# An adaLN block with a state-space layer on 8 cores: another order of TensorE's work in the step over head pairs

## The chip, the cores and the metric

The program runs on the 8 NeuronCores of one Trainium2 chip; each core takes 256 of the 2048 tokens and the cores don't talk to each other. The time is device microseconds of the slowest core. TensorE's clock is granted at 1.2 or at 2.4 GHz, which the profile gives as shares of full speed. Engines are named as in the profile: PE (TensorE matmuls), PEld (its weight loads), DVE (VectorE), ACT (ScalarE), POOL (GpSimd), SP (SyncE, which issues the DMAs here).

## What is computed

```python
x = L0_attn_x                                           # 1 x 2048 x 512
mod = (silu(c) @ wmod)                                  # six vectors of 512: sa, ca, ga, sb, cb, gb
ga = (2 * (ga >= 0) - 1) * maximum(abs(ga), 0.25)       # gb alike
h = layernorm(x) * (1 + ca) + sa
zxbca = h @ W_in.T                                      # x, z, b, c of 32 heads x 64, and a decay rate per head
# per head and token:  S = S * decay + x b^T ;  y = S c + x * D
y = y * silu(z)
y = (y - mean(y)) * rsqrt(var(y) + eps) * gamma + beta  # over 2048 channels
x = x + ga * (y @ W_out.T)
h = layernorm(x) * (1 + cb) + sb
x = x + gb * (gelu(h @ proj1.T + b1) @ proj2.T + b2)
```

## The kernel before, in words

**Tiling.** The recurrence is done in chunks of 128 tokens: a core has one chunk of halo (the tokens ahead of its own) and two chunks of its own. Heads go in 16 pairs of 128 channels. Large products are done in fp32r as three products (high by high, high by low, low by high), so each weight block of 128x512 is split by ACT into its high part (`split_high`, L560) and by POOL into the low part (`split_low`, L479, one `tensor_tensor` with two operands in SBUF). A pair has one block of four such pieces, B, X, C and Z.

**Stages.** The first norm and the projections of pair 0; then 16 steps over pairs, `step(cur, nxt)`, in which every engine has a hand-written order that works on pair `cur` and projects pair `nxt = cur + 1`; then the variance of y, the residual row and the second norm; then the MLP in 16 groups.

**The step on PE.** Transposes of x and b of `cur` into tokens (L1350, L1351); scores b by c into banks 4 and 5 (L1363, tiles of 64 rows by 128 columns); B of `nxt`; the two state increments of `cur` (L1376, tiles of 128x64); dec times x, the within-chunk part of y, into bank 4 (L1383, tiles of 128x64); X of `nxt`; state by decayed c onto the same bank (L1393), which completes y; C, the halo's projection and Z of `nxt`; in step 11 (`GA_AT`) one row sum for the vector ga (L1407); last the product of y with `w_out` into banks 6 and 7 (L1429, L1430, L1436), which waits for `y_hi` of ACT and `y_lo` of DVE of the same pair.

**The step on DVE.** `b_tok` (L995); dec by scores (L1000, one operand in a bank); `gamma_sum` of `nxt` (L964); the four state updates of `cur` (L1016, one operand in a bank); `beta_sum` (L968), `decay_args` (L977, four of 128x128) and `out_low` (L949) of `nxt`; y plus skip (L1031, one operand in a bank) and y by gate (L1035); `y_lo` (L1045); the halo's x and b by token (L957, L958); the gate's product (L985), which waits for ACT's tanh; then in steps 0 to 11 one part of a `late_mod` (L825, L828: the vectors ga, sb, cb, each the sum of four scaled 128x512 tiles), and in steps 11 to 14 one part of the gate vector (`gate_part`).

**The step on ACT.** `x_tok`, two `split_high`, columns of b, `o_hi` (L645), columns of x, `split_high`, columns of c (L638), `e_cum` (L699), then after y: `y_hi` (L704), the decay's exponential (L650), `y_sq` (L708), the fourth `split_high`, tanh of z (L655).

**The step on POOL.** Two `split_low` of block `cur + 2`; `c_dec` of `nxt` (L495), which waits for `cT` and `e_cum`; a third `split_low`; `y_sum` (L527, waits for y) and `yy_sum` (L529, waits for `y_sq`); the fourth `split_low`. SP loads the weight blocks, the cumulated decays and the `w_out` blocks behind these.

**After the last step.** PE adds up the means of y and y squared in bank 5 and finishes the out product; DVE copies the means to SBUF (L1111), squares the mean (L1114) and subtracts (L1115), all of 128x2; ACT takes the root (L748), DVE inverts it and makes the residual row (L1123, L1127), the second norm and its transposed columns (L1511 on PE) before the MLP. POOL meanwhile adds the beta row to both chunks of x (L519).

## Time and profile before

| | |
|---|---|
| time of the runs, us | median 284.66 (283.55 to 284.85) of 3 |
| the profiled execution, us | 282.54 |
| its span on the slowest core (core 2), us | 280.8; the eight cores 276.3 to 280.8 |
| busy on core 2, us | PE 266.4 (95%), PEld 235.5, DVE 211.5 (75%), POOL 171.0 (61%), ACT 150.0 (53%) |
| chain that ended last | PE 83%, DVE 8%, DMA 4%, issue 2% |
| mean DMA rate | 149 GB/s, 41.76 MB |

The span runs from the first to the last instruction on a core; the profiled execution is 1.7 us longer than the longest span. An instruction's record on PE includes its passage through the array, so successive matmuls overlap; the spacing of their starts is what they cost. On DVE and ACT records overlap by some 0.07 and 0.1 us.

### The profile page before, as it was taken

How to read it: one execution, taken by the hardware profiler on the slowest of the kernel's cores; microseconds unless marked ns; L12 is line 12 of the kernel's file. 1: busy time of each engine (PE TensorE's matmuls, PEld its weight loads, DVE VectorE, ACT ScalarE, POOL GpSimd, SP SyncE). 2: the span in 40 equal slices, each digit the busy share in tenths (PEclk: the TensorE clock that was granted, in tenths of full speed). 3: DMA queues.
4: the chain of work that ended last, by engine and by line, in shares of the span. 5: the costliest groups of instructions: out<-in, count | busy, mean ns of one | idle time of the engine just before them, and what ended most of it. 6: DMA issues, size and time to landing. Idle time of an engine off the chain costs nothing.

```text
span 280.8 us, 6172 instructions; the slowest of 8 cores (276.3 to 280.8 us)
## 1 busy us (share of the span) xinstructions
PE 266.4 (95%) x2068; PEld 235.5 (84%) x2068; DVE 211.5 (75%) x453; ACT 150.0 (53%) x334; POOL 171.0 (61%) x158
## 2 busy tenths in 40 slices
PE   6879999999999999999999999999989799999990
PEld 6456898989989899898998998989967699988980
DVE  5727688878988779798788898877967955685833
ACT  4425655565456565555564654746482347676520
POOL 7017598595785956968759569396598025534230
PEclk9986999999999999999999999999999979999998
DMA  7999438948446976555774654657517302575002
GB/s 151 194 348 292 113 99 196 284 158 210 128 105 166 225 192 178 83 162 179 222 190 112 175 156 86 213 125 137 123 43 139 75 0 77 158 209 155 5 6 81
DMA packets 15253, 41.76 MB, mean 149 GB/s; under 512 B 1840, under 2 KB 6128, under 8 KB 12912
## 3 DMA queue, kind: packets, MB, share of 16 engines
q1 hardware_dynamic: 15216, 41.30, 56.9%
q8 instruction: 19, 0.31, 0.4%
q14 instruction: 18, 0.15, 0.2%
HBM read 40.74 MB, written 0.56 MB: 147 GB/s over the span
## 4 chain that ended last, share of the span: by engine, by line
PE 83%; DVE 8%; DMA 4%; issue 2%; SPq 1%; ACT 1%; DVEq 0%; ACTq 0%
PE bank L1184 17%; PE bank L1186 15%; PE bank L1185 15%; PE bank L1363 4%; DMA w_mod_sb<-w_mod_dram 4%; PE bank L1429 3%; PE bank L1558 3%; PE bank L1436 3%; PE bank L1553 3%; PE bank L1555 3%; PE bank L1430 3%; PE bank L1393 2%; PE bank L1383 2%; PE bank L1376 2%; PE bank L1350 1%
## 5 line engine op out<-in xcount | busy, mean ns | idle before, releaser
L479 POOL TENSOR_TENSOR w_lo<-w_raw,w_hi 128x512 fp32r<-128x512 f32 x84 | 118.5, 1426 | 35.1 <-ACT w_hi L560 33.9
L1184 PE MATMUL bank<-hT_hi,w_hi 128*128 128x256 f32 x312 | 92.6, 297 | 0.0
L1186 PE MATMUL bank<-hT_hi,w_lo 128*128 128x256 f32 x312 | 88.3, 283 | 0.0
L1185 PE MATMUL bank<-hT_lo,w_hi 128*128 128x256 f32 x312 | 88.3, 283 | 0.0
L1184 PEld LDWEIGHTS bank<-hT_hi,w_hi 128*128 128x128 f32 x312 | 59.7, 191 | 5.0 <-issue 2.6
L1185 PEld LDWEIGHTS bank<-hT_lo,w_hi 128*128 128x128 f32 x312 | 59.6, 191 | 0.6
L1186 PEld LDWEIGHTS bank<-hT_hi,w_lo 128*128 128x128 f32 x312 | 59.5, 191 | 0.0
L560 ACT CAST w_hi<-w_raw 128x512 fp32r<-128x512 f32 x96 | 58.3, 618 | 1.6 <-PE bank L1558 1.3
L495 POOL TENSOR_TENSOR c_dec<-cT,e_cum 128x256 f32<-128x256 f32 x16 | 13.8, 862 | 46.1 <-ACT cT L638 44.8
L968 DVE SCALAR_TENSOR_TENSOR wb_sum<-o_raw,col,wb_sum 128x512 f32<-128x512 f32 x16 | 21.9, 1370 | 0.5
L844 DVE TENSOR_TENSOR w_lo<-w_raw,w_hi 128x512 fp32r<-128x512 f32 x12 | 14.5, 1205 | 8.4 <-ACT w_hi L560 8.4
L1184 PE MATMUL bank<-w_hi,hT_hi 128*128 128x256 f32 x64 | 18.3, 285 | 0.0
L1186 PE MATMUL bank<-w_hi,hT_lo 128*128 128x256 f32 x64 | 18.1, 284 | 0.0
L1185 PE MATMUL bank<-w_lo,hT_hi 128*128 128x256 f32 x64 | 18.1, 283 | 0.0
L977 DVE SCALAR_TENSOR_TENSOR dec<-cum_b,cum_s,causal 128x128 f32<-128x128 f32 x60 | 18.0, 357 | 0.0
L625 ACT COPY bT<-bank 128x256 f32<-128x256 f32 x16 | 6.0, 373 | 20.9 <-PE bank L1186 20.9
L964 DVE SCALAR_TENSOR_TENSOR wg_sum<-o_raw,col,wg_sum 128x512 f32<-128x512 f32 x16 | 16.5, 1034 | 0.0
L1191 PE MATMUL bank<-ident,ones 128*128 128x128 f32 x90 | 14.4, 331 | 2.1 <-POOL causal L465 2.1
L1191 PEld LDWEIGHTS bank<-ident,ones 128*128 128x128 f32 x90 | 13.8, 244 | 2.1 <-POOL causal L465 2.1
L1045 DVE TENSOR_TENSOR y_lo<-y_raw,y_hi 128x256 fp32r<-128x256 f32 x16 | 9.5, 594 | 8.0 <-ACT y_hi L704 8.0
L767 ACT ACTIVATE y_raw<-bank,col 128x256 f32<-128x256 f32 x16 | 7.6, 474 | 14.6 <-PE bank L1186 12.2
L529 POOL TENSOR_TENSOR yy_sum<-yy_sum,y_sq 128x256 f32<-128x256 f32 x15 | 15.0, 1002 | 0.0
(198 smaller groups left out, 556.9 us busy)
## 6 DMA issues: line engine op xcount, KB each, us to landing
w_raw<-w_blocks_dram SPq DMA_DIRECT2D x14, 1024.0 KB, 5.9
w_raw<-w_blocks_dram SPq DMA_DIRECT2D x16, 512.0 KB, 5.2
o_raw<-w_out_dram SPq DMA_DIRECT2D x16, 256.0 KB, 5.8
w_mod_sb<-w_mod_dram SPq DMA_DIRECT2D x4, 1024.0 KB, 10.4
cum_b<-cum_rows_scratch SPq DMA_DIRECT2D x30, 128.0 KB, 7.9
w_mod_sb<-w_mod_dram SPq DMA_DIRECT2D x8, 256.0 KB, 9.3
w_raw<-w_blocks_dram SPq DMA_DIRECT2D x8, 256.0 KB, 8.0
xin<-x_dram SPq DMA_DIRECT2D x3, 256.0 KB, 4.5
```

The source lines that it names most:

```text
L479: nc.gpsimd.tensor_tensor(w_lo[m % 2][:, part], w_raw[m % 2][:, part], w_hi[m % 2][:, part].bitcast(F32), ALU.subtract).then_inc(wlo_pool, 1)
L495: nc.gpsimd.tensor_tensor(c_dec[i][:], cT[i][:], e_cum[i][:], ALU.mult).then_inc(cdec_ready, 1)
L529: nc.gpsimd.tensor_tensor(yy_sum[:], yy_sum[:], y_sq[i][:], ALU.add).then_inc(ystats_done, 1)
L560: nc.scalar.copy(w_hi[m % 2][:, part], w_raw[m % 2][:, part]).then_inc(whi_ready, 1)
L844: nc.vector.tensor_tensor(w_lo[m % 2][:, part], w_raw[m % 2][:, part], w_hi[m % 2][:, part].bitcast(F32), ALU.subtract).then_inc(wlo_dve, 1)
L964: nc.vector.scalar_tensor_tensor(wg_sum[:], o_raw[n % 2][:], col[:, COL_GAMMA + n:COL_GAMMA + n + 1], wg_sum[:], ALU.mult, ALU.add).then_i ...
L968: nc.vector.scalar_tensor_tensor(wb_sum[:], o_raw[n % 2][:], col[:, COL_BETA + n:COL_BETA + n + 1], wb_sum[:], ALU.mult, ALU.add).then_inc ...
L977: ins = nc.vector.scalar_tensor_tensor(dec[i][:, a, part], row_of(a, part), cum_s[:, c, 2 * n + a:2 * n + a + 1], causal[:], ALU.subtract, ...
L1184: nc.tensor.matmul(bank, lhsT=hi_l, rhs=hi_r, start=start, stop=False)
L1185: nc.tensor.matmul(bank, lhsT=hi_l, rhs=lo_r, start=False, stop=False)
L1186: return nc.tensor.matmul(bank, lhsT=lo_l, rhs=hi_r, start=False, stop=stop)
L1191: nc.tensor.matmul(bank[:, 0:P], lhsT=ones[:], rhs=ident[:], start=True, stop=True)
```

## The change

Pair `nxt`'s scores move to the middle of the step, right behind dec times x and the state increments of `cur`; y of `cur` is completed behind the halo's projection, ahead of Z, in the upper half of bank 3; the out product of pair u is done in step u + 1, between B and X, and the last step does two. On DVE the four state updates move behind `beta_sum`, `decay_args` and `out_low`. The halo by token goes from DVE to ACT (three instructions, behind `e_cum`). The rows sb and cb are made by PE in the last step (`late_row`: four fp32 matmuls of 512 columns, each on 32 columns of the array) and copied by ACT; DVE keeps ga (steps 0 to 3) and gb. ga's row sum moves from step 11 to step 5, into bank 0, and its first gate part goes ahead of y on DVE. gb's weights are loaded behind the last step. One of two beta additions goes from POOL to DVE. The mean alone is copied to SBUF; its square and the variance read the bank.

```diff
-GA_AT, GB_AT = 3 * KT - 1, 2 * KT + 1
+GA_AT, GB_AT = KT + 1, 2 * KT + 1
@@ SP
-                if cur in (KT, 2 * KT):
-                    load_mod(GA + cur // KT + 1)
+                if cur == KT:
+                    load_mod(CB)
...
+            load_mod(GB)                      # behind the last step
@@ POOL, last step
-                    for c in range(OC):
-                        pool.wait_ge(x_loaded[c + 1], 16)
-                        nc.gpsimd.tensor_tensor(x_beta[:, c, :], x_beta[:, c, :], wb_sum[:], ALU.add)...
+                    nc.gpsimd.tensor_tensor(x_beta[:, 1, :], x_beta[:, 1, :], wb_sum[:], ALU.add)...
@@ ACT
+            def halo_by_token(n):
+                act.wait_ge(halo_psum, n + 1)
+                since(act, dstate_psum, n - 1)
+                nc.scalar.copy(x_halo[i][:], ps[2][:, P:2 * P]).then_inc(xhalo_ready, 1)
+                for a in range(2):
+                    head = slice(HD * a, HD * (a + 1))
+                    ins = nc.scalar.activation(b_halo[i][:, head], ps[2][:, head], ACT.Copy,
+                                               scale=w_end[:, 0, 2 * n + a:2 * n + a + 1])
+                ins.then_inc(bhalo_ready, 1)
...
+                if nxt is None:
+                    act.wait_ge(mod_psum, SB + 1)
+                    nc.scalar.copy(mod_sum[SB], ps[0][:]).then_inc(row_act_ready, 1)
                 split_high(m, 2)
                 if nxt is None:
                     split_high(m, 3)
+                    act.wait_ge(mod_psum, CB + 1)
+                    nc.scalar.copy(mod_sum[CB], ps[2][:]).then_inc(row_act_ready, 1)
                     fetch_table(ACT.Sqrt)
...
                     ins.then_inc(ecum_ready, 1)
+                    halo_by_token(nxt)
                 act.wait_ge(y_ready, cur + 1)
@@ DVE, step
                 if nxt is not None:
                     gamma_sum(nxt)
+                if nxt is not None:
+                    beta_sum(nxt)
+                    dve.wait_ge(cum_loaded[nxt % 2], cum_loads(nxt))
+                    decay_args(nxt, lambda a, part: cum_b[nxt % 2][:, a, part])
+                    out_low(nxt)
                 if cur is not None:
                     ...                       # the four state updates
-                if nxt is not None:
-                    beta_sum(nxt)
-                    ...                       # decay_args, out_low
+                if cur == GA_AT:
+                    dve.wait_ge(mod_psum, GA + 1)
+                    gate_part(0, gate_a, ps[0], 0)
                 ...                           # y plus skip, y by gate
+                    if 1 <= u - GA_AT < KT:
+                        gate_part(u - GA_AT, gate_a, None, 0)
+                    if u < KT:
+                        late_mod(GA, u)
                 ...                           # y_lo
                 if nxt is not None:
-                    halo_by_token(nxt)
                     gate_product(nxt)
-                ...                           # gate parts and late_mod at the step's end
@@ DVE, behind the last step
+            nc.vector.tensor_tensor(x_beta[:, 0, :], x_beta[:, 0, :], wb_sum[:], ALU.add)...
             dve.wait_ge(ystat_psum, 1)
-            nc.vector.tensor_copy(yst[:], ps[5][:, 0:4 * OC]...)
-            link(nc.vector.tensor_tensor(yv[:, 3, :], mean, mean, ALU.mult))
-            nc.vector.tensor_tensor(yv[:, 2, :], meansq, yv[:, 3, :], ALU.subtract)...
-            link(nc.vector.tensor_scalar(yv[:, 0, :], yv[:, 2, :], EPS, None, ALU.add))
+            nc.vector.tensor_copy(yst[:, :, 0], stats[:, :, 0])...     # stats: a view of bank 5
+            link(nc.vector.tensor_tensor(yv[:, 3, :], yst[:, :, 0], stats[:, :, 0], ALU.mult))
+            nc.vector.scalar_tensor_tensor(yv[:, 0, :], stats[:, :, 2], EPS, yv[:, 3, :], ALU.add, ALU.subtract)...
@@ PE, the new order of a step
+                (transposes of cur; wait for y_skip of cur - 1)
+                if u == 0: scores(0)
+                project(B_, nxt, 0, bT_psum)
+                if nxt is None: late_row(SB, ps[0])
+                if u > 0: out_product(u - 1)
+                project(X_, nxt, 1, xT_psum)
+                project(C_, nxt, 0, cT_psum)
+                pe.wait_ge(mixed_ready, 2 * (u + 1))
+                (dec times x of cur into bank 3, then its two state increments)
+                scores(nxt)
+                project_halo(nxt)
+                if nxt is None: late_row(CB, ps[2])
+                pe.wait_ge(state_step, 4 * (u + 1))
+                pe.wait_ge(cdec_ready, u + 1)
+                (state by decayed c: y of cur complete)
+                project(Z_, nxt, 1, zT_psum)
+                if cur == GA_AT: (row sum of ga into bank 0)
+                if nxt is None: (sums and means as before, then) out_product(u)
```

## Rows read from the trace of the kernel before

**Rows 1.** Timeline, PE, transposes: start us, us, engine, line, operation, tiles.
```profile
36.11 0.27 PE L1350 MATMUL bank<-ident,xT 128*128 128x128 f32 x1
...
47.82 0.30 PE L1350 MATMUL bank<-ident,xT 128*128 128x128 f32 x1
...
138.01 0.27 PE L1350 MATMUL bank<-ident,xT 128*128 128x128 f32 x1
...
149.20 0.27 PE L1350 MATMUL bank<-ident,xT 128*128 128x128 f32 x1
...
206.20 0.27 PE L1350 MATMUL bank<-ident,xT 128*128 128x128 f32 x1
```

**Rows 2.** Timeline, PEld, around the increments of a step; [idle before <-releaser].
```profile
140.37 0.19 PEld L1186 LDWEIGHTS bank<-hT_hi,w_lo 128*128 128x128 f32 x1
140.70 0.20 PEld L1376 LDWEIGHTS bank<-x_halo,b_halo 128*64 128x64 f32 x4
...
141.52 0.19 PEld L1184 LDWEIGHTS bank<-hT_hi,w_hi 128*128 128x128 f32 x1 [0.17 <-issue]
```

**Rows 3.** Windows, PE: C, halo, Z; out product. us, busy (x), clock, DMA, GB/s.
```profile
143.41:147.81 4.40, 4.40 (x39) 1.00 0.81 206
147.81:149.20 1.39, 1.39 (x8) 1.00 0.60 221
```

**Rows 4.** Timeline, DVE, a step in the middle.
```profile
141.20 0.59 DVE L1016 SCALAR_TENSOR_TENSOR state<-state_in,end_decay,bank 64x64 f32<-64x64 f32 x2 [0.43 <-PE bank L1376]
...
143.63 1.13 DVE L977 SCALAR_TENSOR_TENSOR dec<-cum_b,cum_s,causal 128x128 f32<-128x128 f32 x4
144.68 0.74 DVE L949 SCALAR_TENSOR_TENSOR o_lo<-o_raw,col,o_hi 128x512 fp32r<-128x512 f32 x1
...
145.97 0.43 DVE L1035 SCALAR_TENSOR_TENSOR y_raw<-y_raw,gate 128x256 f32<-128x256 f32 x1
...
148.50 0.42 DVE L985 SCALAR_TENSOR_TENSOR gate<-gate,bank 128x256 f32<-128x256 f32 x1 [0.70 <-ACT gate L655]
```

**Rows 5.** Timeline, DVE, the start of the steps.
```profile
34.70 0.73 DVE L949 SCALAR_TENSOR_TENSOR o_lo<-o_raw,col,o_hi 128x512 fp32r<-128x512 f32 x1
...
36.73 0.42 DVE L985 SCALAR_TENSOR_TENSOR gate<-gate,bank 128x256 f32<-128x256 f32 x1 [0.90 <-ACT gate L655]
...
37.97 1.10 DVE L964 SCALAR_TENSOR_TENSOR wg_sum<-o_raw,col,wg_sum 128x512 f32<-128x512 f32 x1
...
40.56 1.46 DVE L968 SCALAR_TENSOR_TENSOR wb_sum<-o_raw,col,wb_sum 128x512 f32<-128x512 f32 x1
41.94 1.38 DVE L977 SCALAR_TENSOR_TENSOR dec<-cum_b,cum_s,causal 128x128 f32<-128x128 f32 x1
```

**Rows 6.** Timeline, DVE, the last step and the variance of y.
```profile
210.07 0.48 DVE L1031 SCALAR_TENSOR_TENSOR y_raw<-xT,col,bank 128x256 f32<-128x256 f32 x1 [0.81 <-PE bank L1393]
...
214.13 1.18 DVE L1114 TENSOR_TENSOR yv<-yst 128x2 f32<-128x2 f32 x1
```

**Rows 7.** Timeline, PE: ga's row sum, the last L1393, a row by column tiles.
```profile
170.20 1.02 PE L1407 MATMUL bank<-e_hT,ones 128*128 128x512 f32 x2
...
209.32 0.38 PE L1393 MATMUL bank<-c_dec,state 128*128 128x128 f32 x1 [0.47 <-DVE state L1016]
...
16.85 1.45 PE L1199 MATMUL bank<-w_mod_sb,cc_wide 128*32 128x256 f32 x12
```

**Rows 8.** Timeline, POOL, the start of the steps.
```profile
33.94 2.10 POOL L495 TENSOR_TENSOR c_dec<-cT,e_cum 128x256 f32<-128x256 f32 x1 [2.00 <-ACT cT L638]
...
37.22 1.30 POOL L479 TENSOR_TENSOR w_lo<-w_raw,w_hi 128x512 fp32r<-128x512 f32 x1
...
41.42 1.76 POOL L479 TENSOR_TENSOR w_lo<-w_raw,w_hi 128x512 fp32r<-128x512 f32 x1
```

**Rows 9.** Timeline, ACT, a step in the middle.
```profile
147.28 0.40 ACT L708 ACTIVATE y_sq<-y_raw 128x256 f32<-128x256 f32 x1
```

**Rows 10.** Windows, PE, at the second norm; columns as in rows 3.
```profile
224.00:226.00 2.00, 1.78 (x9) 0.59 0.00 0
```

More of the change, by code:

```diff
@@ L1047, in step @@
                 if nxt is not None:
-                    halo_by_token(nxt)
                     gate_product(nxt)
-                if cur is not None and 0 <= cur - GA_AT < KT:
-                    if cur == GA_AT:
-                        dve.wait_ge(mod_psum, GA + 1)
-                    gate_part(cur - GA_AT, gate_a, ps[5], 0)
-                if cur is not None and cur < KT * (GB - GA):
-                    late_mod(GA + cur // KT, cur % KT)
             def carried():
@@ new lines, in late_row, with scores @@
+            def late_row(v, bank):
+                pe.wait_ge(wmod_loaded[v % 2], 16 * (v // 2))
+                for k in range(KT):
+                    ins = nc.tensor.matmul(bank[k * HEADS:(k + 1) * HEADS, :], lhsT=cc_wide[:, k, :],
+                                           rhs=w_mod_sb[v % 2][:, k, :], start=True, stop=True, skip_group_check=True)
+                ins.then_inc(mod_psum, 1)
+            def scores(n):
+                pe.wait_ge(cT_ready, n + 1)
+                since(pe, mixed_ready, 2 * n)
+                for c in range(OC):
+                    part = slice(c * P, (c + 1) * P)
+                    for a in range(2):
+                        head = slice(HD * a, HD * (a + 1))
+                        ins = nc.tensor.matmul(ps[4 + a][:, part], lhsT=bT[n % 2][head, part], rhs=cT[n % 2][head, part],
+                                               start=True, stop=True)
+                ins.then_inc(scores_psum, 1)
@@ new lines, in out_product @@
+            def out_product(n):
+                i, last = n % 2, n == PAIRS - 1
+                pe.wait_ge(yhi_ready, n + 1)
+                pe.wait_ge(ohi_ready, n + 1)
+                pe.wait_ge(olo_ready, n + 1)
+                if n == 0:
+                    pe.wait_ge(cols_ready, 2)
+                for c in range(OC):
+                    part = slice(c * P, (c + 1) * P)
+                    nc.tensor.matmul(ps[6 + c][:], lhsT=y_hi[i][:, part], rhs=o_hi[i][:], start=n == 0, stop=False)
+                    nc.tensor.matmul(ps[6 + c][:], lhsT=y_hi[i][:, part], rhs=o_lo[i][:], start=False, stop=False)
+                    if last and c == 0:
+                        pe.wait_ge(ysq_ready, PAIRS)
+                        y_means(None, y_sq[i], False).then_inc(ystat_psum, 1)
+                pe.wait_ge(ylo_ready, n + 1)
+                for c in range(OC):
+                    part = slice(c * P, (c + 1) * P)
+                    ins = nc.tensor.matmul(ps[6 + c][:], lhsT=y_lo[i][:, part], rhs=o_hi[i][:], start=False, stop=False)
+                    if last:
+                        pe.wait_ge(mrow_ready, 1)
+                        nc.tensor.matmul(ps[6 + c][:], lhsT=minus_means[:, part], rhs=wg_sum[:], start=False,
+                                         stop=True).then_inc(shifted_psum, 1)
+                ins.then_inc(out_psum, 1)
@@ new lines, in step @@
+            def step(cur, nxt):
+                u, i = cur, cur % 2
+                chunks = [slice(c * P, (c + 1) * P) for c in range(OC)]
+                pe.wait_ge(xT_ready, u + 1)
+                pe.wait_ge(bT_ready, u + 1)
+                pe.wait_ge(xhalo_ready, u + 1)
+                pe.wait_ge(bhalo_ready, u + 1)
+                since(pe, y_skip, u)
+                for part in chunks:
+                    nc.tensor.transpose(ps[2][:, part], xT[i][:, part], ident[:])
+                nc.tensor.transpose(ps[3][:, 0:P], bT[i][:, 0:P], ident[:]).then_inc(tok_psum, 1)
+                if u == 0:
+                    pe.wait_ge(decay_arg, 1)
+                    pe.wait_ge(ecum_ready, 1)
+                    scores(0)
@@ L1366, in step @@
                 if nxt is not None:
                     since(pe, cT_ready, nxt)
+                    since(pe, gate_step, int(u > GA_AT))
                     project(B_, nxt, 0, bT_psum)
-                if cur is not None:
-                    pe.wait_ge(btok_ready, u + 1)
-                    pe.wait_ge(xtok_ready, u + 1)
-                    for c, (b, x_by) in enumerate(((b_halo[i][:], x_halo[i][:]), (b_tok[i][:], x_tok[i][:, 0, :]))):
-                        for a in range(2):
-                            head = slice(HD * a, HD * (a + 1))
-                            ins = nc.tensor.matmul(ps[3][head, P * (c + 1) + HD * a:P * (c + 1) + HD * (a + 1)],
-                                                   lhsT=b[:, head], rhs=x_by[:, head], start=True, stop=True)
-                    ins.then_inc(dstate_psum, 1)
-                    pe.wait_ge(mixed_ready, 2 * (u + 1))
-                    for c, part in enumerate(chunks):
-                        for a in range(2):
-                            head = slice(HD * a, HD * (a + 1))
-                            nc.tensor.matmul(ps[4][head, part], lhsT=x_tok[i][:, c, head], rhs=dec[i][:, a, part],
-                                             start=c == 0, stop=False, skip_group_check=True)
@@ L1385, in step @@
+                if nxt is None:
+                    pe.wait_ge(cT_ready, PAIRS)
+                    late_row(SB, ps[0])
+                if u > 0:
+                    out_product(u - 1)
                 if nxt is not None:
```

137 lines of the change are left out of this document (53 added, 84 removed).

## The prediction

> **What bounds the kernel now.** I read the views in this order: the page's busy times and its chain of waits, PE's timeline at one mark per step, PEld's timeline at the edges of the short products, and then DVE, ACT and POOL against each other. PE is busy for 95% of the span and holds 83% of the chain, so first its own step. The transposes L1350 begin each step: a plain step in the middle takes 149.20 - 138.01 = 11.19 us, step 0 takes 47.82 - 36.11 = 11.71, and steps 1 to 14 together 206.20 - 47.82 = 158.38, that is 14 x 11.19 plus 1.7 [rows 1]. The reader should see that nothing waits long in there, and that what is lost lies at the edges of the small tiles. Ahead of the increments the loads are 140.70 - 140.37 = 0.33 apart, and behind dec times x the next product waits 0.17 for "issue" [rows 2], while long products run without a hole at clock 1.00 (36 matmuls of C, halo and Z in 4.40, 0.122 each; six of the out product in 1.39) [rows 3]. So one island of small tiles costs about 0.4, and a step has two (scores; increments with dec times x).
>
> **PE's own step in the new order.** The same matmuls stay. The two islands become one with a change of tile shape inside (128x64, then 64x128): one way in and one way out of two go, the inner change comes. I take 0.2 saved per step, between 0 (the inner change costs as much as both) and 0.4 (it is free); 0.2 because the way in [rows 2] is a change of shape of the same kind. PE alone would then need 10.99 per step. The Trainium skill, "TensorEngine Tiling (Array Packing)", section Key Properties, says that a change of tiling mode drains the engine; by that rule the inner change pays as well, which is the 0.2 and not the 0.4.
>
> **What the new order makes of DVE.** This decides. Before, y of a pair was complete in the middle of PE's step and DVE's passes over weights came between; now y is complete just ahead of Z, and everything that the next y needs on DVE lies behind this one, in one ring. I walk it, from the end of y by gate (Y = 145.97 + 0.43 = 146.40) to the next.
> - Y to the gate's product, through ACT's y_hi, decay, y_sq, split and tanh: 148.50 - 146.40 = 2.10 [rows 4]. The order on ACT there is unchanged; the halo's three instructions come ahead of y_hi, where ACT waits for y anyway (each is smaller than the 0.40 of y_sq [rows 9]).
> - Gate, b_tok, two dec by scores, to gamma_sum's start: 37.97 - 36.73 = 1.24 [rows 5].
> - gamma_sum, beta_sum, four decay_args, out_low, undisturbed: two passes of 0.73 with 0.07 overlap [rows 5], 144.68 - 143.63 = 1.05 for the four, 0.77 [rows 4]: 3.14.
> - four state updates, two groups of 0.59 [rows 4]: 1.22.
> - PE takes up state by c 0.05 later, y plus skip starts 210.07 - 209.32 = 0.75 after it [rows 6, 7], and it and the gate take 0.48 + 0.43 with 0.04 between: 0.95.
> Sum 2.10 + 1.24 + 3.14 + 1.22 + 0.05 + 0.75 + 0.95 = 9.45, under PE's 10.99: undisturbed, the ring would not bind.
>
> **It is disturbed by POOL.** A DVE pass with two operands in SBUF and a POOL pass do not run together. gamma_sum at 37.97 ends 0.55 behind POOL's split of 37.22 (39.07 and 38.52); beta_sum ends at 42.02; POOL's split of 41.42 ends 1.16 after that, at 43.18; the first decay_args, started at 41.94, ends 0.14 later, at 43.32 [rows 5, 8]. So where both queues are full they take turns, and each turn of POOL between two DVE passes costs DVE about 1.0. Where is POOL in the new ring? y_sum goes behind Y, yy_sum waits for y_sq, which ends 1.28 behind Y [rows 4, 9]; yy_sum (counted at 0.7), then three splits, the fourth of this block and the first two of the next, 1.3 each [rows 8], fill the time from Y + 2.1 to Y + 5.9 and longer if held. gamma_sum starts at Y + 2.10 + 1.24 = 3.34, as the first split ends. Then: gamma_sum to 3.91, split to 5.07, beta_sum to 5.62, split to 6.78, first decay_args to 6.92, three more and out_low undisturbed to state's start at 8.41, where 3.34 + 3.14 = 6.48 would have been right. The ring is 9.45 + 1.93 = **11.4 us**, over PE's 10.99 and over the 11.19 of before. Before, the states lay between gamma_sum and beta_sum, and a split went beside them for nothing, since they read a bank. The row that speaks against turns is POOL's c_dec of 33.94: it was held until out_low of 34.70 had ended (36.04 against 35.43) though it had started 0.76 before it [rows 5, 8]: a DVE that was not held itself kept the port over two passes. I take turns, as gamma_sum here does meet a split in flight. The Trainium skill, "SBUF — State Buffer", section Who interferes with whom, says that the one that issues first gets the shared port for the whole instruction and the other waits; by that rule POOL's waiting splits go in turn, the ring is 11.4, and c_dec of 33.94 is an exception to it.
>
> **The sum, against the execution's own 282.54.**
> - Step 0: POOL has five splits in a row there. The first decay_args ends at 43.32 as before [rows 5]; three more (0.79), out_low 0.77, states 1.22 give 46.1, with one more turn of POOL 47.3; I take 46.7. State by c (about 0.5) and Z (12 x 0.122 [rows 3]) bring step 1 to 48.7 against 47.82: +0.9.
> - Steps 1 to 14: 14 x 11.4 = 159.6. In step 5 DVE waits for ga's row sum, which PE does behind Z, before it may do y: 0.5 + 1.46 + 1.02 [rows 3, 7] + a pass of 0.7, instead of 0.75: +2.9, and the ring carries all of it. 162.5 against 158.4: +4.1. (Before, the row sum cost PE about 0.9, which is in the 158.4.) late_mod and gate parts, now behind y in steps 0 to 3 and 6 to 8, hide in the 2.10; if they push yy_sum, up to 0.2 in each. What DVE no longer does (eight passes for sb and cb, the halo) was not in the ring, so it gives nothing back.
> - Step 15: transposes to state by c took 209.32 - 206.20 = 3.1 [rows 1, 7]. Now 0.3 transposes, late_row 0.9 to 1.5, out product 1.39 [rows 3], dec and increments 0.8, edges 0.5, states 1.22 + 0.3: 5.5. For late_row the twelve half-wide records that took 1.45 beside each other stand [rows 7]; one behind another four matmuls would be 3.4. The second late_row hides behind the states. +2.4.
> - Variance: L1114 took 1.18 [rows 6], L1115 the same, held by POOL's beta additions; with an operand in a bank they take some 0.2, as DVE's other reads of a bank aren't stretched: -2.0, of which the beta addition ahead of them on DVE gives back 0.2 (to 0.7): -1.8.
> - PE's clock was at 0.59 at the second norm after PE had run out of fillers [rows 10]; with the norm 1.8 earlier the fillers nearly reach: -0.5, between 0 and -1.6.
> Together 0.9 + 4.1 + 2.4 - 1.8 - 0.5 = **+5.1**: 287.6 for an execution like the profiled one. The median of the runs is 284.66, 2.1 above it, so I forecast **289.8**.
>
> **The rivals.**
> - DVE keeps the port, as against c_dec of 33.94, and PE binds at 10.99. It decides from the point where POOL's first split ends before gamma_sum starts; my margin there is 0.02. Step 0 +0.3; 14 x 10.99 = 153.9 and 2.6 for step 5 (row sum, DVE's late y ahead of the transposes): -1.9; the rest as above +0.1: 283.2, a gain of 0.5%; with the inner edge free (0.2 x 14) 280.4. Chance 0.20.
> - The same, but the edges aren't saved (11.19): 286.0. That the change doesn't do what it says. Chance 0.10.
> - out_low comes behind c_dec as well: c_dec's inputs are ready about Y + 7.7, out_low starts at about 7.6. Then 0.6 more per step: 298.2. Chance 0.07.
> - The forecast, 286.5 to 294 with the ring between 11.2 and 11.7: chance 0.63.
>
> **How the numbers follow.** Likeliest 289.8. The range goes down to the first rival and up to a ring of 11.7: 282.5 to 294.5. About 0.5% (1.4 us) is what a measurement can tell from no change. Faster: most of the first rival, 0.18. Same: the rest of it, the second, and the low end of the forecast, 0.17. Slower: 0.65.
>
> **What would show it.** The mark L1350 should come every 11.4, with PE idle ahead of L1393 by 0.3 or 0.4 in each step and the wait put down to DVE's state; gamma_sum and beta_sum longer than 1.0 with POOL's splits between; step 5 some 2.9 longer. If L1393 never waits and the mark comes every 11.0, the ring is wrong. L1114 near 0.2 shows the variance right. Wrong in size it would be if the ring's POOL turns are one or three instead of two, 1.0 each.

## The result, and the profile after

| | before | after |
|---|---|---|
| time of the runs on the same chip, us | median 284.75 (283.55 to 285.43) of 4 | median 297.61 (296.06 to 298.02) of 4 |
| ratio | | 1.0457, 95% interval 1.0419 to 1.0494 |
| the profiled execution, us | 282.54 | 297.25 |
| its span on the slowest core | 280.8 (core 2) | 295.2 (core 1) |
| first L1350 / L1408 to that of step 15 | 170.1 (169.9 to 170.1 on eight cores) | 184.1 (183.0 to 184.8) |

The change makes the kernel 4.6% slower. The forecast was 289.8 with a range up to 294.5: the sign is right, the time lies 3 us outside. The page of after, slowest core (busy times; the chain by engine; one group, with its idle time):

```profile
PE 269.8 (91%) x2084; PEld 239.7 (81%) x2084; DVE 215.6 (73%) x413; ACT 161.8 (55%) x384; POOL 171.4 (58%) x157
...
PE 36%; DVE 34%; issue 14%; ACT 6%; DMA 3%; SPq 3%; POOL 1%; DVEq 1%; ACTq 0%; POOLq 0%
...
L1456 PEld LDWEIGHTS bank<-c_dec,state 128*128 128x128 f32 x64 | 9.2, 207 | 14.9 <-DVE state L1034 14.9
```

PE's share of the chain fell from 83% to 36%, and 14.9 us of PE's weight loads' idle time stand ahead of state by c (L1456, before L1393), put down to DVE's state update. That is the wait which the forecast named. How it comes step by step is in PE's timeline at the transposes (L1408), against [rows 1]:

```profile
35.20 0.41 PE L1408 MATMUL bank<-ident,xT 128*128 128x128 f32 x2
49.75 0.38 PE L1408 MATMUL bank<-ident,xT 128*128 128x128 f32 x2
...
72.09 0.38 PE L1408 MATMUL bank<-ident,xT 128*128 128x128 f32 x2
83.46 0.38 PE L1408 MATMUL bank<-ident,xT 128*128 128x128 f32 x2
95.45 0.38 PE L1408 MATMUL bank<-ident,xT 128*128 128x128 f32 x2
109.79 0.41 PE L1408 MATMUL bank<-ident,xT 128*128 128x128 f32 x2 [1.39 <-DVE y_raw L1047]
124.83 0.38 PE L1408 MATMUL bank<-ident,xT 128*128 128x128 f32 x2
135.81 0.38 PE L1408 MATMUL bank<-ident,xT 128*128 128x128 f32 x2
147.75 0.38 PE L1408 MATMUL bank<-ident,xT 128*128 128x128 f32 x2
...
219.32 0.38 PE L1408 MATMUL bank<-ident,xT 128*128 128x128 f32 x2
```

Step 3 takes 83.46 - 72.09 = 11.37, step 8 takes 147.75 - 135.81 = 11.94, and so do those behind it; step 0 takes 14.55, step 5 14.34, step 6 15.04. The account of the two profiled executions (core 1 after, core 2 before), with the forecast beside it:

| stretch | before | after | difference | forecast |
|---|---|---|---|---|
| start to step 0 | 36.11 | 35.20 | -0.9 | 0 |
| step 0 | 11.71 | 14.55 | +2.8 | +0.9 |
| steps 1 to 14 | 158.38 | 169.57 | +11.2 | +4.1 |
| step 15 to the first MLP product | 24.84 | 24.52 | -0.3 | +0.1 |
| MLP to the end | 49.70 | 51.39 | +1.7 | 0 |
| sum | | | +14.5 | +5.1 |

The two kinds of plain step show on DVE (step 3's ring, then step 9's): sums over weights (L977, L981), decay_args (L990), out_low (L971), up to the states.

```profile
75.09 0.75 DVE L977 SCALAR_TENSOR_TENSOR wg_sum<-o_raw,col,wg_sum 128x512 f32<-128x512 f32 x1
75.76 1.79 DVE L981 SCALAR_TENSOR_TENSOR wb_sum<-o_raw,col,wb_sum 128x512 f32<-128x512 f32 x1
77.47 2.16 DVE L990 SCALAR_TENSOR_TENSOR dec<-cum_b,cum_s,causal 128x128 f32<-128x128 f32 x4
79.55 0.74 DVE L971 SCALAR_TENSOR_TENSOR o_lo<-o_raw,col,o_hi 128x512 fp32r<-128x512 f32 x1
...
150.75 1.86 DVE L977 SCALAR_TENSOR_TENSOR wg_sum<-o_raw,col,wg_sum 128x512 f32<-128x512 f32 x1
152.53 1.77 DVE L981 SCALAR_TENSOR_TENSOR wb_sum<-o_raw,col,wb_sum 128x512 f32<-128x512 f32 x1
154.23 1.12 DVE L990 SCALAR_TENSOR_TENSOR dec<-cum_b,cum_s,causal 128x128 f32<-128x128 f32 x4
155.28 1.22 DVE L971 SCALAR_TENSOR_TENSOR o_lo<-o_raw,col,o_hi 128x512 fp32r<-128x512 f32 x1
```

The same stretches on POOL (three splits in one row, then c_dec):

```profile
73.89 4.80 POOL L483 TENSOR_TENSOR w_lo<-w_raw,w_hi 128x512 fp32r<-128x512 f32 x3
79.56 1.33 POOL L499 TENSOR_TENSOR c_dec<-cT,e_cum 128x256 f32<-128x256 f32 x1 [0.87 <-ACT cT L640]
...
149.51 4.25 POOL L483 TENSOR_TENSOR w_lo<-w_raw,w_hi 128x512 fp32r<-128x512 f32 x3
155.21 0.75 POOL L499 TENSOR_TENSOR c_dec<-cT,e_cum 128x256 f32<-128x256 f32 x1 [1.45 <-ACT cT L640]
```

In both, two passes of DVE are longer by about 1.1 each: two turns of POOL, the forecast's number. In the first they are beta_sum (L981) and the first decay_args, in the second gamma_sum (L977) and beta_sum. In the first, out_low is issued 0.01 ahead of c_dec and takes 0.74 (c_dec is held, 1.33); in the second c_dec is 0.07 ahead, takes its undisturbed 0.75, and out_low takes 1.22. That order makes 0.48 of the 0.57 between 11.37 and 11.94.

Steps 0, 5 and 6, on PE (windows: busy of each engine, then granted clock, DMA share, GB/s):

```profile
46.00:48.00 2.00, 1.71 (x8) 1.72 (x9) 0.69 (x2) 0.00 (x0) 0.00 (x0) 0.54 0.78 201
...
119.00:121.00 2.00, 0.07 (x1) 0.00 (x0) 1.93 (x5) 0.78 (x3) 0.38 (x1) 1.00 0.44 131
121.00:123.00 2.00, 1.63 (x7) 1.63 (x8) 0.66 (x3) 0.00 (x0) 0.00 (x0) 0.56 0.52 135
...
257.00:265.00 8.00, 8.00 (x50) 7.47 (x49) 5.21 (x8) 4.78 (x10) 3.87 (x3) 0.81 0.65 192
```

PE's timeline at state by c, in step 0 and in step 9:

```profile
46.29 1.22 PE L1456 MATMUL bank<-c_dec,state 128*128 128x128 f32 x4 [2.33 <-DVE state L1034]
...
157.69 0.71 PE L1456 MATMUL bank<-c_dec,state 128*128 128x128 f32 x4 [0.68 <-DVE state L1034]
```

DVE's timeline in steps 0, 5 and 6, and at the variance:

```profile
39.75 4.69 DVE L990 SCALAR_TENSOR_TENSOR dec<-cum_b,cum_s,causal 128x128 f32<-128x128 f32 x4
...
108.44 0.69 DVE L888 TENSOR_SCALAR gate_a<-bank 128x512 f32<-128x512 f32 x1 [3.10 <-PE bank L1465]
...
116.89 2.64 DVE L990 SCALAR_TENSOR_TENSOR dec<-cum_b,cum_s,causal 128x128 f32<-128x128 f32 x4
...
227.38 1.76 DVE L1124 TENSOR_TENSOR xin<-xin,wb_sum 128x512 f32<-128x512 f32 x1
229.37 0.16 DVE L1127 COPY yst<-bank 128x2 f32<-128x2 f32 x1 [0.24 <-PE bank L1348]
229.57 0.16 DVE L1129 TENSOR_TENSOR yv<-yst,bank 128x2 f32<-128x2 f32 x1
```

In step 0 the decay_args take 4.69 instead of 1.05: every one meets a POOL pass. PE waits 2.33 for the states, and behind that wait its clock is at 1.2 GHz (0.54), so that state by c takes 1.22 instead of 0.71 and the 12 matmuls of Z go at half speed. In step 5 DVE waits 3.10 for ga's row. In step 6 the decay_args meet two passes more (2.64), PE has run dry again and its clock falls again (0.56). In the MLP the clock stood at 0.81 from 257 to 265, while PE was busy throughout; this held core 0 and core 1 up by 1.7 us (44.7 from the first product to the last, 43.0 on four other cores, 43.8 on the remaining two). In its MLP no other kernel here loses more than 0.3 us.

### The profile page after: what moved, and what is told of

The parts are those of the page before. It is cut to its first block, busy times and chain, and to the rows that moved or that the text cites. A ratio compares the mean times of both kernels' runs of the same rounds, so it can differ in the third digit from the quotient of the medians.

```text
span 295.2 us, 6220 instructions; the slowest of 8 cores (292.2 to 295.2 us)
## 1 busy us (share of the span) xinstructions
PE 269.8 (91%) x2084; PEld 239.7 (81%) x2084; DVE 215.6 (73%) x413; ACT 161.8 (55%) x384; POOL 171.4 (58%) x157
## 4 chain that ended last, share of the span: by engine, by line
PE 36%; DVE 34%; issue 14%; ACT 6%; DMA 3%; SPq 3%; POOL 1%; DVEq 1%; ACTq 0%; POOLq 0%
DVE dec L990 8%; DVE wb_sum L981 6%; PE bank L1198 5%; PE bank L1199 5%; PE bank L1200 5%; DVE o_lo L971 4%; DVE state L1034 4%; PE bank L1456 4%; DMA w_raw<-w_blocks_dram 3%; DVE dec L1013 3%; ACT w_hi L562 3%; PE bank L1594 3%; PE bank L1599 3%; PE bank L1596 3%; DVE y_raw L1047 2%
## 5 line engine op out<-in xcount | busy, mean ns | idle before, releaser
L1198 PEld LDWEIGHTS bank<-hT_hi,w_hi 128*128 128x128 f32 x312 | 61.6, 197 | 2.5 <-ACT w_hi L562 1.1
L529 POOL TENSOR_TENSOR y_sum<-y_sum,y_raw 128x256 f32<-128x256 f32 x15 | 13.4, 897 | 32.9 <-DVE y_raw L1051 32.9
L981 DVE SCALAR_TENSOR_TENSOR wb_sum<-o_raw,col,wb_sum 128x512 f32<-128x512 f32 x16 | 27.4, 1714 | 0.0
L990 DVE SCALAR_TENSOR_TENSOR dec<-cum_b,cum_s,causal 128x128 f32<-128x128 f32 x60 | 25.1, 476 | 0.0
L977 DVE SCALAR_TENSOR_TENSOR wg_sum<-o_raw,col,wg_sum 128x512 f32<-128x512 f32 x16 | 24.5, 1534 | 0.0
L1456 PE MATMUL bank<-c_dec,state 128*128 128x128 f32 x64 | 12.2, 318 | 11.4 <-DVE state L1034 11.1
L724 ACT CAST y_hi<-y_raw 128x256 fp32r<-128x256 f32 x16 | 6.5, 406 | 27.7 <-DVE y_raw L1051 27.7
L1456 PEld LDWEIGHTS bank<-c_dec,state 128*128 128x128 f32 x64 | 9.2, 207 | 14.9 <-DVE state L1034 14.9
L659 ACT COPY x_halo<-bank 128x128 f32<-128x128 f32 x16 | 4.2, 265 | 29.6 <-PE bank L1200 29.6
L1047 DVE SCALAR_TENSOR_TENSOR y_raw<-xT,col,bank 128x256 f32<-128x256 f32 x16 | 7.7, 480 | 14.1 <-PE bank L1456 14.1
```

Of the source, the lines that this page charges most:

```text
L977: nc.vector.scalar_tensor_tensor(wg_sum[:], o_raw[n % 2][:], col[:, COL_GAMMA + n:COL_GAMMA + n + 1], wg_sum[:], ALU.mult, ALU.add).then_i ...
L981: nc.vector.scalar_tensor_tensor(wb_sum[:], o_raw[n % 2][:], col[:, COL_BETA + n:COL_BETA + n + 1], wb_sum[:], ALU.mult, ALU.add).then_inc ...
L990: ins = nc.vector.scalar_tensor_tensor(dec[i][:, a, part], row_of(a, part), cum_s[:, c, 2 * n + a:2 * n + a + 1], causal[:], ALU.subtract, ...
L1047: nc.vector.scalar_tensor_tensor(y_raw[i][:], xT[i][:], col[:, COL_SKIP + u:COL_SKIP + u + 1], ps[3][:, OWN:2 * OWN], ALU.mult, ALU.add).t ...
L1198: nc.tensor.matmul(bank, lhsT=hi_l, rhs=hi_r, start=start, stop=False)
L1456: ins = nc.tensor.matmul(ps[3][:, OWN + c * P:OWN + (c + 1) * P], lhsT=state[i][:, c, :], rhs=c_dec[i][:, part], start=False, stop=True, s ...
```

## The experiments

Theory: what DVE does between y and the next y is a ring, and POOL's passes lengthen it by the turns that they take with DVE's passes of two SBUF operands; PE alone would need 10.99. Rivals: the ring is too long by its own order, or PE's new order costs the time; ga's row alone costs it; and, once turns are to be taken away, that the two engines' passes simply add up, so that a turn saved comes back elsewhere. Below, "marks" are the periods of the transposes.

**POOL's splits cut short, after and before.**

```diff
-                part = slice(piece * E, (piece + 1) * E)
+                part = slice(piece * E, piece * E + (E if m < 2 else E // 8))
```

On the changed kernel:

> The changed kernel with POOL's splits of blocks 2 and on cut to 64 of 512 columns (the low parts of the other columns stay those of blocks 0 and 1, so the output is left wrong). Theory 1 (the ring on DVE binds because POOL's splits and c_dec take turns with DVE's passes over weights): each turn shrinks from about 1.1 us to about 0.2, the ring falls to about 9.8 and PE binds again, L1408 every 11.0 us in steps 1 to 4 and 7 to 14 instead of 11.4 and 11.9; step 0 keeps most of its 13 to 14.5, as four of its splits are of block 1; S0 to S15 falls from 184 to about 169, the time from 297.6 to 283 (281 to 286). Theory 2 (the ring is too long by its own order, or PE's new order costs the time): the marks stay within 0.2 of 11.4 and 11.9 and the time stays over 294.

On the kernel before:

> The kernel before with POOL's splits of blocks 2 and on cut to 64 of 512 columns (the low parts of the other columns stay those of blocks 0 and 1, so the output is left wrong). Theory 1 (before, PE alone sets the step, 11.19, and the new order of the matmuls saves 0.2 of it, as 10.99 with narrow splits says): L1350 stays at 11.19 in the plain steps; only the variance and the beta additions could gain, up to 1.0; ratio 0.995 to 1.000. Theory 2 (before, the shared port sets 11.19): the mark falls under 11.1, ratio under 0.992.

Measured: 0.9914 (0.9886 to 0.9942) and 0.9848 (0.9805 to 0.9891) of the kernel before. PE's timeline of the first, one step:

```profile
148.68 0.38 PE L1408 MATMUL bank<-ident,xT 128*128 128x128 f32 x2
159.67 0.38 PE L1408 MATMUL bank<-ident,xT 128*128 128x128 f32 x2
```

and of the second:

```profile
136.44 0.38 PE L1350 MATMUL bank<-ident,xT 128*128 128x128 f32 x2
147.64 0.38 PE L1350 MATMUL bank<-ident,xT 128*128 128x128 f32 x2
```

With POOL out of the way the changed kernel's mark is 10.99 on all cores in 13 of the 14 steps behind step 0, and step 5 takes 13.39; the time from step 0 to step 15 falls from 183.8 (mean of the cores) to 166.7. So PE's order doesn't cost the time and DVE's ring is shorter than 10.99 by itself: only POOL's passes make it bind. Step 0 fell to 10.46, further than expected, since three of the six splits of that stretch are of block 2 and so narrow, and the decay_args meet less. Before, the plain mark stays at 11.19: there PE alone sets it, and the new order of the matmuls saves 11.19 - 10.99 = 0.20 a step. The ratio 0.985 of that kernel is more than expected: it gains 1.2 between step 0 and step 15 (168.75 against 170.0, in step 0 and the two or three steps of 11.5) and 1.9 in the variance stage (from the copy of the means to the reciprocal 1.18 instead of 3.07), together 3.1 of some 4.1; the rest is open.

**c_dec held back.**

```diff
                 if nxt is not None:
+                    pool.wait_ge(state_step, 4 * cur + 1)
                     decayed_c(nxt)
```

> The changed kernel with POOL's c_dec of the next pair made to wait for the first state update of this step, so that it can't go ahead of DVE's out_low. Theory 1 (the mark is 11.93 and not 11.37 in steps where c_dec issues 0.07 ahead of out_low and holds it from 0.74 to 1.22 us): L1408 every 11.4 in steps 1 to 4 and 7 to 14, none at 11.9; S0 to S15 falls from 184 by 5 to 7 (step 0 and step 6 lose the turns of c_dec and of the split behind it as well), the time to 1.020 to 1.028 of before, from 1.046. Theory 2 (11.93 has another cause, PE's or the weights' loads): the mark stays at 11.9 in steps 8 to 14, ratio over 1.04.

Measured: 1.0166 (1.0117 to 1.0214), 288.87 us. Steps 8 to 14 take 11.45 on every core instead of 11.93, steps 1 to 4 11.4 to 11.5, step 0 11.6; step 0 to step 15 174.9 in the mean, less by 8.9. The gain is larger than expected, as step 0 and step 6 (12.05) lose their extra turns too. Theory 1 holds: whether c_dec goes ahead of out_low is what makes a step 11.4 or 11.9. DVE's out_low in one step of it:

```profile
164.67 0.74 DVE L972 SCALAR_TENSOR_TENSOR o_lo<-o_raw,col,o_hi 128x512 fp32r<-128x512 f32 x1
```

c_dec comes at 165.68, beside the states, and takes 0.73.

**ga's row ahead of state by c.** PE's row sum moves from behind Z to the place where PE waits for the states.

```diff
+                if cur == GA_AT:
+
+                    pe.wait_ge(modsum_step, KT)
+                    pe.wait_ge(cT_ready, nxt + 1)
+                    nc.tensor.matmul(ps[0][:], lhsT=ones[:], rhs=mod_sum[GA], start=True, stop=True).then_inc(mod_psum, 1)
                 pe.wait_ge(state_step, 4 * (u + 1))
...
-                if cur == GA_AT:
-
-                    pe.wait_ge(modsum_step, KT)
-                    nc.tensor.matmul(ps[0][:], lhsT=ones[:], rhs=mod_sum[GA], start=True, stop=True).then_inc(mod_psum, 1)
```

> The changed kernel with PE's row sum of ga (step 5) moved from behind Z to ahead of state by c, where PE waits for DVE's states anyway, so that DVE's pass over it lies in the 0.8 us between the states and y. Theory 1 (step 5 is 14.3 and step 6 13.6 to 15.0 because y of step 5 waits 3.0 for that row, and step 6 then meets one POOL turn more and a PE clock at 1.2 GHz behind PE's long wait): step 5 and 6 fall to 11.9 each, no stretch of steps 1 to 14 has a granted clock under 0.95, S0 to S15 falls by 4.5 (4 to 5.5), time 293. Theory 2 (PE's 0.9 us for the row sum stand in the ring either way): step 5 falls to 12.8 only, time 294.5 to 295.

Measured: 1.0368 (1.0315 to 1.0421). Step 5 takes 11.9, step 6 12.1 on seven cores (13.2 on core 0), the eight cores' mean from step 0 to step 15 falls from 183.8 to 179.9: 4.0, at the low end of what was expected. In steps 5 and 6 the clock stays up; in step 0 it still falls on some cores. In the medians the gain is smaller (0.9% of 283, 2.5 us); in the profiled execution the slowest core begins its steps at 38.66, the others at 33.6 to 37.5, which lies ahead of this edit. Whether that is all of the difference is open.

**out_low behind the states, alone and with ga's row moved.**

```diff
                     decay_args(nxt, lambda a, part: cum_b[nxt % 2][:, a, part])
-                    out_low(nxt)
...
+                if nxt is not None:
+                    out_low(nxt)
```

> The changed kernel with DVE's out_low moved from ahead of the four state updates to right behind them, beside PE's state by c. Theory 1 (everything ahead of the states on DVE is in the ring, out_low with 0.74 us, 1.22 where c_dec goes first): the states start 0.75 to 1.2 earlier; if out_low then ends before y can start, the mark comes every 11.0, if POOL's split of that time holds it, y starts up to 0.5 late and the mark comes every 11.2 to 11.3. Time 288 to 292. Theory 2 (the wait ahead of state by c isn't set by DVE's place of the states): the mark stays at 11.4 and 11.9, time 296 to 298.

> The changed kernel with both edits of the runs before: out_low behind the states, and the row sum of ga ahead of state by c. Theory 1 (they act at different places and add): steps alternate 10.99 and 11.55 as with out_low alone, steps 5 and 6 fall from 13.3 and 12.9 to the same pair, S0 to S15 from 173.9 to 170.5, ratio to before 1.000 to 1.005. Theory 2 (with out_low in the 0.8 us between the states and y, DVE's pass over ga's row no longer fits there): step 5 stays 0.7 longer, ratio over 1.005.

Measured: 1.0139 (1.0089 to 1.0190) and 1.0062 (1.0032 to 1.0092). Both steps that were offered as alternatives occur, in turn: 10.99, 11.55, 10.99, 11.57. DVE's decay_args and out_low of the first kernel in a short step, and its out_low in a long one:

```profile
136.84 1.61 DVE L990 SCALAR_TENSOR_TENSOR dec<-cum_b,cum_s,causal 128x128 f32<-128x128 f32 x4
...
139.61 0.75 DVE L971 SCALAR_TENSOR_TENSOR o_lo<-o_raw,col,o_hi 128x512 fp32r<-128x512 f32 x1
...
150.42 1.23 DVE L971 SCALAR_TENSOR_TENSOR o_lo<-o_raw,col,o_hi 128x512 fp32r<-128x512 f32 x1
```

and POOL's third split in the same steps:

```profile
138.26 1.33 POOL L483 TENSOR_TENSOR w_lo<-w_raw,w_hi 128x512 fp32r<-128x512 f32 x1
...
149.81 1.29 POOL L483 TENSOR_TENSOR w_lo<-w_raw,w_hi 128x512 fp32r<-128x512 f32 x1
```

The split that ended at 139.59 let the next out_low (139.61) through; the one that ended at 151.10 held it until 151.65. But the short step has its turn too: there c_dec (137.51) falls on the last decay_args, and the four take 1.61 instead of 1.13. From y to y both steps take 11.28 on DVE (141.34 to 152.62 in the long one), and the alternation is only in where the turn of 0.48 falls. With ga's row moved too, step 5 falls to 11.83 and step 6 to 10.99, but step 7 rises to 12.81 on five cores: there the same edit meets c_dec and a split at the last two decay_args (2.70 for the four). From step 0 to step 15 it takes 170.7 to 171.7, where 170.5 was expected.

**The third split held until out_low is done.**

```diff
                     decayed_c(nxt)
+                    pool.wait_ge(olo_ready, nxt + 1)
                 split_low(m, 2)
```

> The run beside it with one more wait: POOL's third split of a step waits for out_low, which it held from 0.75 to 1.23 us in every other step. Theory 1 (turns, each to be had back where the order is set by hand): L1408 every 11.0 in all steps, step 0 falls from 12.4 to 11.4 as that split no longer holds the last decay_args, S0 to S15 about 166; with the tail as in the runs before, the ratio is 0.987 to 0.992, under the kernel before. Theory 2 (POOL's and DVE's passes with two operands in SBUF add up to about 11.1 us a step, so a turn taken away here comes back elsewhere): the mean step stays at 11.25, ratio 1.000.

Measured: 1.0351 (1.0306 to 1.0396): 8.7 us worse than the same kernel without the wait. Step 0 does take 11.38, but the others take 11.9 to 12.05. DVE's y by gate in one step:

```profile
180.91 1.11 DVE L1053 SCALAR_TENSOR_TENSOR y_raw<-y_raw,gate 128x256 f32<-128x256 f32 x1
```

and POOL's third split there:

```profile
180.44 1.30 POOL L483 TENSOR_TENSOR w_lo<-w_raw,w_hi 128x512 fp32r<-128x512 f32 x1 [2.42 <-DVE o_lo L972]
```

Theory 1 fell here, and theory 2, which had 11.25 a step and a ratio of 1.000, didn't come out either. The split now begins behind out_low and lies over y by gate, which has two operands in SBUF as well and takes 1.11 instead of 0.43; y is the ring itself. So a turn of 0.69 came for the 0.48 of every other step, and c_dec, which fell on the decay_args in every other step, now does so in nearly every one (1.61 to 1.68 for the four): y comes every 11.95 instead of 11.28.

**The third split beside the states, c_dec behind it.** Is it the sum of the passes, or their place?

```diff
                 if nxt is not None:
-                    decayed_c(nxt)
+                    pool.wait_ge(state_step, 4 * cur + 1)
                 split_low(m, 2)
+                if nxt is not None:
+                    decayed_c(nxt)
```

with out_low behind the states and ga's row moved, as above.

> The changed kernel with out_low behind the states, the row sum of ga ahead of state by c, and on POOL the third split of a step put ahead of c_dec and made to wait for the first state update. Theory 1 (what counts is which DVE pass a POOL pass meets): the split then lies beside the four state updates, which read a bank; c_dec, which isn't wanted before the next step's state by c, follows beside y plus skip and ends about when y by gate starts; decay_args and out_low meet nothing. The ring is about 10.9, PE binds: L1408 every 11.0 in all steps but step 5 (11.8), step 0 at 11.0, S0 to S15 about 166, ratio to before 0.987 to 0.992. Theory 2 (the passes add up to about 11.1 us of the port a step, so that any order gives that back, as the wait for out_low did): steps at 11.3 or more, ratio 1.000 or over.

Measured: **0.9853 (0.9816 to 0.9890)**, 278.81 against 282.74 us: faster than both kernels. Marks 10.99 in every step but 0 (10.9) and 5 (11.83), on all cores; step 0 to step 15 165.6. DVE in one step, from the last states:

```profile
157.48 0.59 DVE L1035 SCALAR_TENSOR_TENSOR state<-state,e_cum,bank 64x64 f32<-64x64 f32 x2
158.10 0.94 DVE L973 SCALAR_TENSOR_TENSOR o_lo<-o_raw,col,o_hi 128x512 fp32r<-128x512 f32 x1
159.08 0.48 DVE L1050 SCALAR_TENSOR_TENSOR y_raw<-xT,col,bank 128x256 f32<-128x256 f32 x1
159.59 0.42 DVE L1054 SCALAR_TENSOR_TENSOR y_raw<-y_raw,gate 128x256 f32<-128x256 f32 x1
```

and POOL beside it:

```profile
157.20 1.29 POOL L483 TENSOR_TENSOR w_lo<-w_raw,w_hi 128x512 fp32r<-128x512 f32 x1 [1.86 <-DVE state L1035]
158.46 1.19 POOL L499 TENSOR_TENSOR c_dec<-cT,e_cum 128x256 f32<-128x256 f32 x1
```

The split runs beside the states and costs out_low 0.2; c_dec is the one that waits (1.19), and ends at 159.65, just behind the start of y by gate, which takes its undisturbed 0.42. Same passes, same engines: from step 0 to step 15 it takes 13.4 us less than with the split held for out_low (179.0), where only the places of the split and of c_dec differ. It is the place; how much each of the two moves gives by itself was not run. Against after (183.8) it is 18.3 less, of which the place of ga's row gave 4.0 by itself.

**The variance alone, on the kernel before** (the mean alone copied, its square and the variance from the bank, one beta addition on DVE, as in the change).

> The kernel before with only the variance part of the change (the mean of squares read from the bank, eps added in the same instruction, one of the two beta additions on DVE instead of POOL). Theory 1 (L1114 and L1115 were held by POOL's additions, 1.18 each instead of 0.16): from the copy of the mean to the reciprocal 0.8 us instead of 3.0, a gain of 2.2 and up to 0.6 more where PE's clock at the second norm stays up: 282.3 (281.7 to 282.8) against 284.7. Theory 2 (the beta addition on DVE is held by POOL's last split and comes ahead of the copy, so it gives most of it back): a gain under 1.2, time 283.5 to 284.7.

Measured: 0.9935 (0.9905 to 0.9965), a gain of 1.9 us. From the copy to the reciprocal 0.80 instead of 3.06, but the copy comes 8.36 behind the transposes of step 15 instead of 7.73. DVE of its slowest core:

```profile
212.38 1.77 DVE L1111 TENSOR_TENSOR xin<-xin,wb_sum 128x512 f32<-128x512 f32 x1
214.07 0.15 DVE L1114 COPY yst<-bank 128x2 f32<-128x2 f32 x1
```

Both theories are right in part: 2.26 gained, 0.63 given back by the beta addition, which POOL holds to 1.77. No core has a low clock at the second norm.

**DVE's states put back right behind gamma_sum**, with beta_sum, decay_args and out_low behind them, in the changed kernel.

> The changed kernel with DVE's states right behind gamma_sum, as in the kernel before, and beta_sum, the decay_args and out_low behind them. Theory 1 (in the new order of the matmuls the increments end only 7.4 us behind y, so what DVE does behind the states lies in the ring whole): states from y + 7.5, then 2.5 us of passes and a turn of POOL ahead of y: the mark comes every 12.5 to 13.2, S0 to S15 about 200, ratio 1.08 to 1.11. Theory 2 (the place of the states on DVE is itself what cost the time): ratio at or under 1.02.

Measured: 1.1004 (1.0927 to 1.1081). Six cores had a mean clock of 0.89 here (0.81 through most of the steps) and a mark of 13.13, two had 0.99 and 12.39, so only the latter are compared with the other kernels, and the ratio, which goes by the slowest core, holds more than the edit (core 7, PE):

```profile
86.38 0.41 PE L1408 MATMUL bank<-ident,xT 128*128 128x128 f32 x2 [1.22 <-DVE y_raw L1047]
98.77 0.41 PE L1408 MATMUL bank<-ident,xT 128*128 128x128 f32 x2 [1.22 <-DVE y_raw L1047]
```

PE waits 1.22 for y in each step. Even there this is 0.46 a step worse than the 11.93 of the change, and 186.2 from step 0 to step 15, 2.4 more than after. 200 was expected: the turn of POOL that I counted came (beta_sum takes 1.69 in every step), but the states start 6.76 behind y and not 7.5. The sign is that of theory 1, and the step lies just under its 12.5 to 13.2: with y at the end of PE's step the passes over weights do belong ahead of the states.

## Why the prediction was right and wrong

Against the kernel before, the profiled execution took 14.5 us more where 5.1 were forecast. The 9.4 between them are the steps of 11.9, with c_dec ahead of out_low (4.3), step 6 (3.6), step 0 (1.9) and the MLP (1.7), less 2.1 that the start, steps 1 and 7 and the stretch from step 15 to the MLP gave back.

- **The bound moves from PE to a ring on DVE: right.** Walked as forecast: gate's product at y + 2.10 (149.55 - 147.45), gamma_sum at y + 3.30 (3.34), and undisturbed it would not bind, as the kernel with narrow splits shows.
- **PE alone 10.99, 0.20 saved: right**, 10.99 against 11.19 with POOL cut short in both kernels. The change of tile shape within the merged island costs nearly as much as one way in or out: the starts are 0.15 apart there, and 0.21 and 0.20 at the island's two ends (narrow splits, changed kernel). The Trainium skill, "TensorEngine Tiling (Array Packing)", section Key Properties, says that a change of mode drains the engine. These runs agree: two small-tile islands made into one with a change inside save 0.20 and not 0.4.
- **Two turns of POOL, ring 11.4: right** in steps 2 and 3 (11.37, with PE waiting 0.32 ahead of state by c in step 3, as forecast) and, with c_dec held back, in all plain steps (11.4 to 11.5). The passes that meet them are those of the walk only in part: step 3 has them on beta_sum and decay_args, as walked, but in steps 8 to 14, all but step 11, they fall on gamma_sum and beta_sum. The margin of 0.02 by which I had the first split end ahead of gamma_sum went the other way (in step 3 gamma_sum starts at 75.09 and that split ends at 75.19), and the turns came all the same.
- **"out_low comes behind c_dec as well" at a chance of 0.07: the step that failed.** I had c_dec's inputs ready "about Y + 7.7" and out_low at "about 7.6", 0.1 apart, and took the order that this gave as nearly sure, so all steps went in at 11.4. C_dec and out_low were issued at y + 7.76 and y + 7.75 in step 3, and at y + 7.76 and y + 7.83 in step 9, where the turn on gamma_sum had made out_low 0.08 later: a difference that no walk over rounded rows can settle. Eight of the fourteen steps took 0.55 more than 11.4 that way, 4.3 us in all; with c_dec held back the plain ones of them take 11.45, so nearly all of it is the order. That rival's 298.2 is within 1 us of the time that was measured, but this is luck: its mechanism holds in those steps only, and other terms made up the rest. The Trainium skill, "SBUF — State Buffer", section Who interferes with whom, says that the issue order decides who blocks. For these two passes the rows agree: out_low takes 1.22 when second by 0.07, and c_dec 1.33 when second by 0.01 (DVE's records overlap by some 0.07, so this is at the limit of what their starts can tell). Two other rows don't. C_dec of 33.94 in the kernel before [rows 5, 8] was issued 0.76 ahead of out_low and held all the same; and gamma_sum of step 9, issued at 150.75 and so 0.02 ahead of POOL's second split, was held until 0.55 behind that split's end (152.61):

```profile
150.77 1.29 POOL L483 TENSOR_TENSOR w_lo<-w_raw,w_hi 128x512 fp32r<-128x512 f32 x1
```

- **Step 0, +0.9 forecast, +2.8 measured: too low, and its walk wrong.** The states ended 46.23 - 35.20 = 11.03 behind the first transposes. My 46.7 was 46.7 - 36.11 = 10.59 behind them, so the walk accounts for 0.44 of the miss, and that it isn't more is luck. The first decay_args ended 5.93 behind the transposes and not 7.21, as the states no longer lie ahead of it; the other three took 3.31, where I had 0.79 and at most one turn of POOL: two splits and c_dec came between them. The rest, 1.5 on this core, is PE's clock: after a wait of 2.33, state by c and Z ran at 1.2 GHz. On the three cores whose clock stayed up step 0 took 13.1. Step 1 took part of it back (10.97, since the ring had slack by then).
- **Step 5, +2.9 forecast: right** (14.34 against 11.37). **Step 6, which I left at 11.4, was missed**: 15.04, or 13.6 where the clock stayed up. y of step 5 came 3 late, but the transposes wait only for y plus skip, so PE began step 6 at 109.79, 0.3 ahead of the end of y (110.09) where it is otherwise 0.3 behind; c_dec came at y + 7.17 instead of 7.76, and it and the split behind it fell on the last two decay_args (2.64 instead of 1.05). With the row moved, steps 5 and 6 take 11.9 and 12.1 (13.2 on core 0); with the splits cut short and the row in its late place, step 6 takes 11.0. So it takes both, the late y and the passes that it meets.
- **Step 15, +2.4: right in size, not in its terms.** The copy of the means comes 10.05 behind the transposes instead of 7.73, +2.3. But late_row, which I counted at 0.9 to 1.5 in the path, isn't in it: PE then waits 0.17 for dec by scores. What lengthens the step is that y of step 14 comes only as step 15 begins, so the gate, b_tok, dec by scores and the states of the last pair all lie behind it.
- **Variance, -1.8: -2.2** (0.82 instead of 3.04). Its give-back of 0.2 to 0.7 isn't on the path here: L1124 ended 0.24 ahead of the means. In the old order it was, 0.63. **The clock at the second norm, -0.5: right**, 13.66 instead of 14.07 from the reciprocal to the MLP, on the core that had been slow [rows 10]; on the others 0.13 are lost.
- **The MLP, 0 forecast, +1.7**, from a clock of 0.81. Why it fell is open: the change doesn't touch the MLP, and none of the other kernels here shows it there, among them the one that differs from the change by one row sum. The same 0.81 stood on six cores in the steps of the kernel with the states first.

## What to carry to other kernels

When y or any other loop-carried result moves to the end of a step, walk the ring of every engine that it passes, and where two engines share a port, ask for each long pass which pass of the other it will meet: a POOL pass beside DVE passes that read a bank is free (1.29 and 0.59 for the split and two state updates of the kernel at 0.985), beside passes of two SBUF operands one waits for the other (a DVE pass of 0.74 takes 1.8). Two issues that the walk puts within 0.1 us of each other are a coin, to be given half the chance, or to be settled by a wait that fixes the order. Such a wait must name what the held pass will meet instead: holding the split for out_low put it over y (1.035), holding it for the states put it beside them (0.985).

## What the runs showed of the hardware

- PE's clock fell to 1.2 GHz behind a single wait of 2.3 us (0.54 and 0.56 in the windows behind the waits of steps 0 and 6), on five of the eight cores in step 0 and on six in step 6 of the same execution; the step is then longer by up to 1.5 (14.5 against 13.1, 15.0 against 13.6). Behind waits of 0.68 in each step it stayed at 1.00.
- In the MLP the clock stood at 0.81 for more than 8 us on cores 0 and 1, with PE busy all the time, and for a shorter time on cores 6 and 7; the other four had 1.00. On core 1 it is 0.81 in every 2 us from 254 to 268, which is neither 1.2 nor 2.4 GHz. In the kernel with the states first it stood at 0.81 through most of the steps on cores 0 to 5, and at 1.00 on cores 6 and 7.
- Which of two passes on the shared port goes first hangs on hundredths of a us. In steps 1 to 14 of the changed kernel, over all cores and wherever the two began within 0.3, out_low went first where it began ahead of c_dec or up to 0.01 behind it (16 times), and was held where it began 0.01 to 0.14 behind (77 times). Gamma_sum began while a split was in flight, and the next split went ahead of it in all 76 cases in which that one began no more than 0.03 behind gamma_sum; it went either way at 0.05 to 0.08, and gamma_sum went first at 0.17 and more.
- Steps lock into patterns: with the same instructions, 11.37 or 11.93 in a row, by the order of out_low and c_dec; or 10.99 and 11.55 in turn, where POOL's turn of 0.48 falls on the decay_args in the short step and on out_low in the long one, and y comes every 11.28 in both.
